# Cross-attention and a routed FFN on one core: another order for the last batch's steps and for the first maxima

## The chip, the cores and the metric

The kernel runs on one core of a Trainium2 chip. The metric is the device time of one execution in microseconds (us). The five engines are TensorE (PE, its weight loads PEld), VectorE (DVE), ScalarE (ACT), GpSimd (POOL) and SyncE (SP); each works through its own list of instructions in the order in which it was written, and they meet through semaphores.

## The reference, cut to what matters

```python
# x (8, 256, 256), ctx (8, 120, 256), 16 heads of 16, 8 experts
x = x + xattn(layernorm(x), ctx, ctx)      # q, k, v projections, masked softmax, Wo
# routed FFN on the 2048 tokens
hs = layernorm(x).reshape(-1, 256)
probs = softmax(hs @ router_w + router_b)
idx, gate = argmax(probs), probs[idx]
out = x + gate * (hs @ expert_w[idx] + expert_b[idx])
```

## The kernel before

The eight batches (B = 8, two tiles of 128 tokens each) pass through a pipeline written out by hand. Iteration i, from -1 to 7, holds the projections of batch A = i+2 (keys, values, layer norm, queries), the row maxima of batch M = i+1, the transposed scores, exponentials and values product of batch i, output projection and residual of batch C = i-1, and the routing of batch R = i-2. Each iteration is cut into slots f = 0 to 7, and every engine's list follows these slots. The maxima of a batch are two halves: PE's `mx(b, h)` writes four PSUM banks, DVE's `maxima(b, h)` reduces them (L1040), `turn_max(b)` transposes the result (L472) and ACT's `max_copy(b)` stores it, for the scores `st(b, 0)` (L485, L489). Queries are `a_queries` on PE (L419), `queries_high` on ACT (L752) and `queries_low` on DVE (L970); keys and values have the same kind of steps (`keys_high` L740, `keys_low` L945, `values` L954). Keys and values projections share one PSUM bank, so PE waits for the reader of one before it writes the other.

Routing: `c_hidden_turn`, `hidden_high` and `c_logits` give the router's logits; DVE's `route_logits` and `route_choice` pick the expert; PE's `r_ranks` counts places and DVE's `slots` gives each token its row in a DRAM table sorted by expert; POOL's `scatter(b)` writes the batch's normalised rows there with two indirect DMAs (L357). The tokens are sorted in two phases, batches 0 to 4 and batches 5 to 7. When all of a phase is scattered, `block_rows(p)` and `block_experts(p)` on DVE find where each block of 128 rows lies and which expert it has. There are 17 blocks in the first phase and 13 in the second, 30 in all.

A block passes through: SP loads it (`load_block`, L258) into one of twelve buffers, PE transposes it (L582), ACT copies it (`block_copy`, L717), PE multiplies it with its expert's bias and weights (L596, L598; `block_step(j)` on PE holds the transposes of block j and the products of block j-2), DVE adds the residual (`block_out`, L1073; `block_step(j)` on DVE is the output of block j-2), and POOL stores it with an indirect DMA (`store_block`, L362). Block j of 12 or more is loaded only when the store of block j-12 has landed. The first block of the second phase, block 17, also needs every scatter of batches 5, 6 and 7. After the last iteration these steps are interleaved by hand with what is left of batches 5, 6 and 7.

## Time and profile before

| | |
|---|---|
| median of 3 runs | 225.09 us (224.78 to 226.68) |
| profiled execution, its own time | 225.74 us |
| its span, first to last instruction | 223.8 us |
| mean granted TensorE clock | 0.968 of full speed |
| PE busy, PEld, DVE, ACT, POOL | 87%, 60%, 61%, 50%, 31% |

Rows have a start and a duration in us; "[idle before <-releaser]" is the time for which the engine waited and what ended it. "issue" is time in which the engine waited for nothing that the profile shows, "remote" a release by something that the profile doesn't show. The starts of matmuls are recorded and their ends modelled.

### The profile page before, as it was taken

The numbers are of one execution on the slowest core, as the hardware profiler recorded it, in microseconds if no ns is written. First come the engines' busy times: TensorE is split into PE (matmuls) and PEld (weight loads), VectorE is DVE, ScalarE is ACT, GpSimd is POOL, SyncE is SP. The second block draws the span as 40 slices with busy tenths as digits, with TensorE's granted clock in tenths as the row PEclk, the third lists the DMA queues.
The fourth block names the chain that finished last, engine by engine and source line by source line (L and its number), as shares of the span: only waits on it lengthen the run. The fifth ranks groups of instructions, "written<-read, shape, count | busy, mean of one in ns | idle before, by whom it ended". The sixth has DMA issues, their size and how long they took to land.

```text
span 223.8 us, 4949 instructions
## 1 busy us (share of the span) xinstructions
PE 193.8 (87%) x1652; PEld 135.0 (60%) x1652; DVE 136.2 (61%) x471; ACT 110.8 (50%) x243; POOL 69.5 (31%) x103
## 2 busy tenths in 40 slices
PE   6879896999999999999999899888799829977930
PEld 2647464666686676767767555555698708755810
DVE  4588765758668868885981973974566553232320
ACT  2556675585785676576586365275433112221200
POOL 6360810010110330221130040130445755654742
PEclk9999999999999999999999999999999976999985
DMA  6799900290000020020020020025965724975100
GB/s 206 268 322 342 366 25 3 76 309 0 3 0 0 6 97 0 1 97 0 3 96 0 3 94 3 0 97 175 280 240 187 224 81 132 307 228 152 61 15 0
DMA packets 15162, 25.18 MB, mean 113 GB/s; under 512 B 2687, under 2 KB 7070, under 8 KB 15137
## 3 DMA queue, kind: packets, MB, share of 16 engines
q1 hardware_dynamic: 11698, 16.65, 23.6%
q0 software_dynamic: 2720, 6.32, 7.5%
q10 hardware_dynamic: 720, 1.91, 2.4%
q8 instruction: 14, 0.23, 0.4%
q14 instruction: 10, 0.07, 0.1%
HBM read 14.33 MB, written 12.37 MB: 119 GB/s over the span
## 4 chain that ended last, share of the span: by engine, by line
PE 69%; DVE 12%; issue 6%; ACT 5%; DMA 2%; another core or an unknown queue 2%; POOL 1%; POOLq 1%; SPq 0%; ACTq 0%; DVEq 0%
PE ps L419 13%; PE ps L598 11%; PE ps L529 6%; PE ps L489 6%; DVE nm L1040 6%; PE ps L485 5%; PE ps L413 5%; PE ps L459 4%; PE ps L500 4%; PE ps L582 3%; PE ps L463 3%; ACT pr L724 2%; DMA ctxs<-in_ctx_dram 2%; PE ps L596 2%
## 5 line engine op out<-in xcount | busy, mean ns | idle before, releaser
L724 ACT ACTIVATE pr<-ps 120x512 f32<-120x512 f32 x64 | 33.1, 602 | 18.5 <-PE ps L489 18.5
L1040 DVE TENSOR_REDUCE nm<-ps 128x4 bf16<-128x480 f32 x64 | 37.5, 650 | 5.0 <-PE ps L463 5.0
L362 POOL DMA_INDIRECT out_dram<-ob,hb x30 | 29.6, 985 | 20.4 <-DVE ob L1073 10.3
L598 PE MATMUL ps<-ew,bT 128*128 x120 | 32.8, 398 | 0.0
L1073 DVE SCALAR_TENSOR_TENSOR ob<-ps,hb 128x256 f32<-128x256 f32 x30 | 14.2, 481 | 29.0 <-PE ps L598 19.9
L717 ACT ACTIVATE bT<-ps 128x256 f32<-128x256 f32 x30 | 11.1, 382 | 38.6 <-PE ps L582 20.5
L348 POOL TENSOR_TENSOR rs<-ve,mhalf 128x2 f32<-128x2 f32 x8 | 5.7, 708 | 75.1 <-DVE ve L922 75.1
L598 PEld LDWEIGHTS ps<-ew,bT 128*128 128x128 f32 x120 | 21.8, 201 | 1.8
L324 POOL TENSOR_TENSOR rs<-ve,mhalf 128x2 f32<-128x2 f32 x8 | 5.7, 707 | 44.9 <-DVE ve L922 41.9
L357 POOL DMA_INDIRECT rows_by_expert<-xr,slot x16 | 16.0, 1002 | 8.3 <-issue 4.2
L500 PE MATMUL ps<-pr,va 120*32 120x256 f32 x256 | 17.5, 386 | 0.7 <-ACT pr L724 0.5
L485 PE MATMUL ps<-tT,sel 128*120 128x512 bf16 x64 | 17.7, 389 | 0.4
L730 ACT ACTIVATE ou<-ps 128x512 f32<-128x512 f32 x16 | 9.6, 597 | 16.5 <-PE ps L500 16.4
L582 PE MATMUL ps<-identf,hb 128*128 128x128 f32 x60 | 12.1, 287 | 5.9 <-issue 5.9
L596 PE MATMUL ps<-ebp,oner 128*128 x30 | 11.5, 384 | 6.4 <-DVE ob L1073 3.8
L459 PE MATMUL ps<-idm,tT 128*128 128x480 bf16 x64 | 16.4, 367 | 0.6 <-ACT qH L752 0.2
L529 PE MATMUL ps<-w_nat,oT 128*128 128x256 f32 x64 | 16.0, 380 | 0.0
L419 PE MATMUL ps<-xT,w_nat 128*128 128x256 f32 x64 | 15.7, 388 | 0.0
L582 PEld LDWEIGHTS ps<-identf,hb 128*128 128x128 f32 x60 | 8.0, 149 | 10.0 <-issue 8.2
L917 DVE BATCH_NORM_STATS2 st<-xr 128x6 f32<-128x256 f32 x32 | 12.0, 418 | 2.4 <-DMA xr<-in_x_dram 2.1
L970 DVE SCALAR_TENSOR_TENSOR qL<-ps,bqk,qH 128x256 fp32r<-128x256 f32 x16 | 7.0, 478 | 9.7 <-ACT qH L752 9.7
L419 PEld LDWEIGHTS ps<-xT,w_nat 128*128 128x128 f32 x64 | 11.6, 190 | 2.0 <-ACT xT L747 0.5
(139 smaller groups left out, 362.2 us busy)
## 6 DMA issues: line engine op xcount, KB each, us to landing
hb<-rows_by_expert SPq DMA_DIRECT2D x30, 257.0 KB
rows_by_expert<-zer SPq DMA_DIRECT2D x2, 2056.0 KB, 12.1
xr<-in_x_dram SPq DMA_DIRECT2D x8, 256.0 KB, 4.7
ew<-in_expert_w_dram SPq DMA_DIRECT2D x2, 1024.0 KB, 9.5
ctxs<-in_ctx_dram ACTq DMA_DIRECT2D x1, 840.0 KB, 5.1
out_dram<-ob,hb POOLq DMA_INDIRECT x30
w_nat<-in_Wk_dram ACTq DMA_DIRECT2D x1, 256.0 KB, 3.7
w_nat<-in_Wq_dram ACTq DMA_DIRECT2D x1, 256.0 KB, 4.6
```

The costliest lines, as they stand in the source:

```text
L357: pool.indirect_dma_start(rows_d[p], bass.IndirectOffsetOnAxis(ap=slot[:, t:t + 1], axis=0), xr[:, t, :], None).then_inc(s(f"d_sc{p}"), 16)
L362: pool.indirect_dma_start(out_rows, bass.IndirectOffsetOnAxis(ap=hb[:, j % HR, C_ID:C_ID + 1].bitcast(U32), axis=0), ob[:, j % HR, :], Non ...
L419: t = pe.matmul(out_ap, l(k), r(k), start=(k == 0), stop=(k == KC - 1))
L459: pe.matmul(SC[r][:, 0:G * S], tT[:, b, 0, h * P:(h + 1) * P], idm[:, :].unsqueeze(1).to_broadcast([P, G, S]), start=True, stop=False)
L485: pe.matmul(SC[r][0:S, :], sel[:, 2 * r + e, :], tT[:, b, :, :], start=True, stop=False)
L500: t = pe.matmul(OVg[32 * j:32 * j + 32, g % 2, :], va[:, b % 3, G * g + j, :, :], pr[:, 2 * (g % 2) + j // 2, j % 2, :], start=True, stop= ...
L529: t = pe.matmul(PJk[:, h, :], oT[:, k, h * P:(h + 1) * P], w_nat[:, 3, k, :], start=False, stop=(k == KC - 1))
L582: t = pe.transpose(TURN[j % 2][:, k * P:(k + 1) * P], hb[:, j % HR, C_HN + k * P:C_HN + (k + 1) * P], identf[:, :])
L596: pe.matmul(prod, oner[:, :], ebp[:, bass.ds(e, 1), :], start=True, stop=False)
L598: t = pe.matmul(prod, bT[:, m % 3, k, :], ew[:, k, bass.ds(e, 1), :], start=False, stop=(k == KC - 1))
L724: act.activation(pr[:, r, :, :], SC[r][0:S, :], ACT.Exp, scale=SCALE).then_inc(s("a_exp"), 1)
L1040: v.tensor_reduce(nm[:, b % 2, h, :, 2 * r:2 * r + 2], SC[r][:, 0:G * S].rearrange("p (c e s) -> p c e s", c=KC, e=2), AX_X, ALU.max, nega ...
```

## The change

The edits keep all arithmetic and change the order of steps:

- At the start (i = -1), `mx(0, 1)` comes ahead of the layer-norm transposes of batch 1, `turn_max(0)` and `max_copy(0)` come ahead of batch 1's queries, and the values of batch 1 come behind its queries, on PE and on DVE. DVE's `ln1_apply(1)` goes behind `maxima(0, 0)`.
- The memsets of the bias operands `oner` and `ebp` leave `late_constants` for a function of their own, called in iteration 1, with `ebp` in four pieces.
- In the tail, the hidden turns, logits, choices, ranks and slots of batches 6 and 7 come ahead of up to two more blocks' steps on PE, ACT and DVE, and POOL's scatters of batches 6 and 7 come ahead of two and four stores.

```diff
-        NLATE = 15
+        NLATE = 12
...
-            sp.wait_ge(s("c_late"), NLATE)
+            sp.wait_ge(s("c_ebp"), 2 + E // 2)
...
-                pool.memset(oner[:, :].bitcast(F32), 0.0).then_inc(n, 1)
-                pool.memset(ebp[:, :, :].bitcast(F32), 0.0).then_inc(n, 1)
-                pool.wait_ge(n, NLATE - 3)
-                pool.memset(oner[0:2, :].bitcast(F32), 1.0).then_inc(n, 1)
+                pool.wait_ge(n, NLATE - 2)
...
+            def bias_operands():
+                n = s("c_ebp")
+                pool.memset(oner[:, :].bitcast(F32), 0.0).then_inc(n, 1)
+                for e in range(0, E, 2):
+                    pool.memset(ebp[:, e:e + 2, :].bitcast(F32), 0.0).then_inc(n, 1)
+                pool.wait_ge(n, 1)
+                pool.memset(oner[0:2, :].bitcast(F32), 1.0).then_inc(n, 1)
...
+                if i == 1:
+                    bias_operands()
...
             rsqrt2(B - 1)
-            for j in range(1, 6):
+            for j in range(1, 4):
                 store_block(j)
             scatter(B - 2)
-            for j in range(6, 9):
-                store_block(j)
+            store_block(4)
             scatter(B - 1)
-            for j in range(9, NB):
+            for j in range(5, NB):
                 store_block(j)
```

On PE at i = -1, and in the tail:

```diff
                             a_keys(A)
+                            mx(M, 1)
...
                         if i == -1:
-                            mx(M, 1)
-                            a_values(A)
+                            turn_max(M)
...
                             a_queries(A)
+                        if i == -1:
+                            a_values(A)
...
-                        if isM:
+                        if isM and i >= 0:
                             read("v_slot", R - 1)
                             turn_max(M)
...
             c_project(B - 1)
+            c_hidden_turn(B - 2)
             block_step(3)
-            c_hidden_turn(B - 2)
+            c_logits(B - 2)
             block_step(4)
-            c_logits(B - 2)
             block_step(5)
+            pe.wait_ge(s("a_hT"), B - 1)
+            r_ranks(B - 2)
+            c_hidden_turn(B - 1)
             block_step(6)
-            pe.wait_ge(s("a_hT"), B - 1)
-            c_hidden_turn(B - 1)
-            r_ranks(B - 2)
+            c_logits(B - 1)
             block_step(7)
-            c_logits(B - 1)
             block_step(8)
-            block_step(9)
-            block_step(10)
             r_ranks(B - 1)
-            for j in range(11, NB + 2):
+            for j in range(9, NB + 2):
                 block_step(j)
```

On ACT `max_copy(M)` of i = -1 moves from slot 7 to slot 3, and in the tail `hidden_high` and `gate_exp` of batches 6 and 7 each go ahead of one block copy. On DVE:

```diff
-            ln1_apply(1)
             v.wait_ge(s("d_bv"), 16)
             values(0)
...
                         if i == -1:
                             maxima(M, 0)
+                            ln1_apply(A)
                             keys_low(A)
+                            maxima(M, 1)
...
-                        if i == -1:
-                            maxima(M, 1)
-                            values(A)
...
                             queries_low(A)
+                        if i == -1:
+                            values(A)
...
             hidden_offset(B - 2)
-            block_step(0)
-            block_step(1)
             block_step(2)
             residual(B - 1)
             block_step(3)
-            block_step(4)
             hidden_offset(B - 1)
             route_logits(B - 2)
+            route_choice(B - 2)
+            block_step(4)
             block_step(5)
-            route_choice(B - 2)
+            slots(B - 2)
             block_step(6)
-            slots(B - 2)
+            route_logits(B - 1)
+            route_choice(B - 1)
             block_step(7)
-            route_logits(B - 1)
             block_step(8)
-            route_choice(B - 1)
+            slots(B - 1)
+            block_rows(1)
             block_step(9)
             block_step(10)
-            slots(B - 1)
-            block_rows(1)
-            block_step(11)
-            block_step(12)
             block_experts(1)
-            for j in range(13, NB + 2):
+            for j in range(11, NB + 2):
                 block_step(j)
```

## Rows read from the trace of the kernel before

**Rows 1.** Timeline of PE, 12 to 26 us: start, duration, line, what

```profile
13.27 0.49 PE L463 MATMUL ps<-kbH,qH 32*128 32x240 f32 x8
14.90 1.15 PE L419 MATMUL ps<-ctxs,w_nat 128*128 128x120 f32 x8 [1.14 <-DVE va L954]
18.86 1.89 PE L419 MATMUL ps<-xT,w_nat 128*128 128x256 f32 x8
20.68 0.39 PE L472 MATMUL ps<-identb,nm 128*8 128x128 bf16 x4
21.00 1.15 PE L419 MATMUL ps<-ctxs,w_nat 128*128 128x120 f32 x8
22.14 1.07 PE L485 MATMUL ps<-tT,sel 128*120 128x512 bf16 x4
24.82 1.12 PE L419 MATMUL ps<-w_nat,ctxs 128*120 128x256 f32 x4 [0.70 <-DVE kL L945]
```

**Rows 2.** Timeline of DVE, 12 to 25 us

```profile
13.05 1.47 DVE L936 TENSOR_SCALAR xn<-xr,mv,rs 128x256 f32<-128x256 f32 x2
14.77 2.34 DVE L1040 TENSOR_REDUCE nm<-ps 128x4 bf16<-128x480 f32 x4
17.99 2.35 DVE L1040 TENSOR_REDUCE nm<-ps 128x4 bf16<-128x480 f32 x4 [0.39 <-PE ps L463]
20.26 0.42 DVE L954 TENSOR_TENSOR va<-ps,bv_b 120x256 f32<-120x256 f32 x1
23.40 0.86 DVE L970 SCALAR_TENSOR_TENSOR qL<-ps,bqk,qH 128x256 fp32r<-128x256 f32 x2
24.19 0.58 DVE L945 SCALAR_TENSOR_TENSOR kL<-ps,bqk,kH 128x120 f32<-128x120 f32 x2
```

**Rows 3.** Timeline of ACT and POOL at the start

```profile
20.79 0.84 ACT L752 ACTIVATE qH<-ps,bqk 128x256 fp32r<-128x256 f32 x2 [2.22 <-PE ps L419]
...
12.17 1.80 POOL L312 MEMSET ebp<- 128x2048 f32 x1
```

**Rows 4.** Timeline of DVE, 48 to 51 us

```profile
48.09 0.73 DVE L936 TENSOR_SCALAR xn<-xr,mv,rs 128x256 f32<-128x256 f32 x2 [0.81 <-POOL rs L324]
50.87 0.88 DVE L970 SCALAR_TENSOR_TENSOR qL<-ps,bqk,qH 128x256 fp32r<-128x256 f32 x2 [2.04 <-ACT qH L752]
```

**Rows 5.** Windows of the tail: us, busy (count) of each engine, clock, DMA share, GB/s

```profile
179.70:182.42 2.72, 0.00 (x0) 0.03 (x1) 1.12 (x6) 0.39 (x1) 1.51 (x2) 0.96 0.17 60
182.42:184.79 2.37, 0.66 (x2) 0.27 (x3) 1.96 (x8) 0.38 (x1) 1.31 (x2) 0.50 0.38 146
184.79:189.12 4.33, 4.33 (x13) 3.49 (x14) 1.31 (x4) 0.77 (x2) 2.71 (x3) 0.51 0.27 80
```

**Rows 6.** The chain that ended last, 179 to 211 us

```profile
179.70 2.72 issue
182.42 0.95 PE ps L582 x2
183.80 0.99 issue
189.62 0.86 PE ps L598 x4
190.82 0.86 PE ps L598 x4
210.79 4.10 another core or an unknown queue
```

**Rows 7.** Timeline of POOL, tail: the six scatters' DMAs and some of 30 stores

```profile
165.57 0.72 POOL L348 TENSOR_TENSOR rs<-ve,mhalf 128x2 f32<-128x2 f32 x1 [1.71 <-DVE ve L922]
166.68 1.04 POOL L362 DMA_INDIRECT out_dram<-ob,hb  x1 [0.40 <-issue]
174.48 0.97 POOL L357 DMA_INDIRECT rows_by_expert<-xr,slot  x1 [0.30 <-issue]
181.81 0.97 POOL L357 DMA_INDIRECT rows_by_expert<-xr,slot  x1 [1.21 <-issue]
183.08 0.96 POOL L357 DMA_INDIRECT rows_by_expert<-xr,slot  x1 [0.30 <-issue]
217.48 0.98 POOL L362 DMA_INDIRECT out_dram<-ob,hb  x1 [0.30 <-issue]
218.76 0.98 POOL L362 DMA_INDIRECT out_dram<-ob,hb  x1 [0.30 <-issue]
```

**Rows 8.** Timelines of SP, DVE and ACT in the tail

```profile
188.13 14.60 SPq L258 DMA_DIRECT2D hb<-rows_by_expert  x13
...
181.15 0.18 DVE L1006 TENSOR_TENSOR rk<-ps,oh 128x16 f32<-128x16 f32 x1 [3.14 <-remote]
183.89 0.26 DVE L1028 TENSOR_REDUCE ra<-place 128x13 int32<-128x104 f32 x1
...
181.89 0.39 ACT L717 ACTIVATE bT<-ps 128x256 f32<-128x256 f32 x1 [6.16 <-remote]
```

**Rows 9.** Timeline of PE, 192 to 216 us: the steps after a gap

```profile
192.18 0.41 PE L582 MATMUL ps<-identf,hb 128*128 128x128 f32 x2 [0.50 <-issue]
197.13 0.38 PE L596 MATMUL ps<-ebp,oner 128*128 x1 [0.85 <-ACT bT L717]
205.87 0.38 PE L596 MATMUL ps<-ebp,oner 128*128 x1 [1.05 <-DVE ob L1073]
215.65 0.38 PE L596 MATMUL ps<-ebp,oner 128*128 x1 [2.75 <-DVE ob L1073]
```

**Rows 10.** Timeline of DVE, 166 to 171 us: routing of batch 6

```profile
166.76 0.15 DVE L1066 SCALAR_TENSOR_TENSOR nb<-mv,rs 128x2 f32<-128x2 f32 x1
167.15 0.18 DVE L977 TENSOR_TENSOR lg<-ps,rb_b 128x16 f32<-128x16 f32 x1 [0.24 <-PE ps L419]
168.12 0.17 DVE L987 TENSOR_SCALAR ixf<-ix 128x2 f32<-128x2 uint32 x1
168.87 0.35 DVE L991 TENSOR_SCALAR oh<-iota,ixf 128x8 bf16<-128x8 f32 x2
169.74 0.17 DVE L1002 RECIPROCAL xr<-sm 128x2 f32<-128x2 f32 x1
170.40 0.17 DVE L1007 TENSOR_REDUCE slot<-rk 128x2 uint32<-128x16 f32 x1
```

More of the change, by code:

```diff
@@ L175, in xattn_moe_kernel @@
         for n in ("d_w0 d_w1 d_w2 d_w3 d_e d_bqk d_mk d_bv d_bias d_z0 d_z1 d_c0 d_c1 d_sc0 d_sc1 d_ebs d_ebp "
-                  "c_pool c_late c_warm c_dve a_T a_mk a_kbH a_kbL "
+                  "c_pool c_late c_ebp c_warm c_dve a_T a_mk a_kbH a_kbL "
                   "g_r1 g_r2 p_xT p_q p_k p_v p_st p_pv p_mx p_T p_ot p_on p_op p_hT p_lg "
@@ L590, in block_step @@
                         pe.wait_ge(s("d_ebp"), 32)
-                        pe.wait_ge(s("c_late"), NLATE)
+                        pe.wait_ge(s("c_ebp"), 2 + E // 2)
                         pe.wait_ge(s("d_e"), 16 * KC)
@@ L853, in _ @@
                             keys_masked_high(A)
+                            max_copy(M)
                         if A + 1 < B:
@@ L868, in _ @@
                             out_copy(i, 1)
-                        if i == -1:
-                            max_copy(M)
                         if isA:
@@ L883, in _ @@
             block_copy(2)
+            hidden_high(B - 2)
             block_copy(3)
-            hidden_high(B - 2)
             block_copy(4)
             hidden(B - 1)
+            gate_exp(B - 2)
             block_copy(5)
-            gate_exp(B - 2)
+            hidden_high(B - 1)
             block_copy(6)
-            hidden_high(B - 1)
             block_copy(7)
-            block_copy(8)
             gate_exp(B - 1)
-            for j in range(9, NB):
+            for j in range(8, NB):
                 block_copy(j)
@@ L1114, in _ @@
                     if f == 4:
-                        if i == -1:
-                            maxima(M, 1)
-                            values(A)
                         if A + 1 < B:
```

## The prediction

> **What bounds the kernel now.** I read the chain that ended last first, then each engine's timeline at the start and in the tail, then the windows of the tail. The chain is on PE almost everywhere in the middle, where iterations repeat; an order that shifts the start of that part shifts all that follows, because nothing in it waits for anything outside. The two ends are another matter. At the start, DVE's maxima and PE alternate [rows 1, 2]. In the tail, the reader should compare two paces. PE's own pace is 1.20 us a block (L598 begins at 189.62 and at 190.82 [rows 6]); POOL's is 1.28 us a store (217.48 to 218.76 [rows 7]). Neither explains the tail, since PE has gaps: 2.72 us at 179.70, then 6.70 us in which the granted clock is 0.50 to 0.51 [rows 5, 6], and gaps before 197.13, 205.87 and 215.65 [rows 9], the last from the 4.10 us of an unknown releaser at 210.79 [rows 6]. None of PE's gaps after 176 us ends with a landed block. The second phase's loads begin at 188.13 [rows 8] and PE takes block 17 at 192.18 after a gap of 0.50 [rows 9]. So the thing that the tail's edits bring forward, the second phase's first load, wasn't what ended last.
>
> **The start.** Before, PE projected batch 1's queries at 18.86, under the second maxima of batch 0, and only `turn_max(0)` (20.68) and the keys of batch 2 (21.00) stood between those maxima and the first scores at 22.14 [rows 1]. I follow the new order with the durations of before. DVE comes free of the queries at 13.05 [rows 2]; values 0.42, so about 13.5. PE's first maxima bank is there by about 13.6 (L463 begins at 13.27, [rows 1]). First maxima 2.3: 15.9. `ln1_apply(1)`, now free of POOL's long memset, 0.73 as in [rows 4] instead of 1.47, and `keys_low(1)` 0.58: 17.2. Second maxima 2.35: 19.5. That is 0.8 earlier than before (17.99 + 2.35 = 20.3), which is the gain that the edit makes. Now its price: PE waits for them with `turn_max(0)`, 0.39: 19.9. Only then the queries of batch 1, 1.89: 21.8, against 20.8. ACT's `queries_high` 0.84 [rows 3]: 22.6. DVE's `queries_low(1)` 0.86: 23.4. `values(1)`, which now stands behind it, 0.42: 23.8. PE's keys of batch 2 share a bank with those values, wait for them, and take 1.15: 24.9. The first scores stand behind those keys on PE: 24.9 instead of 22.14, **2.7 later**. Some comes back: before, PE waited 0.70 for `keys_low(2)` behind the scores (24.82 [rows 1]), and part of that wait is now covered. Ends: 2.0 (2.7 - 0.70) and 2.7; the fourth exponential frees the last bank for the next maxima and follows the scores directly, so I take **2.3 later**. From there on the order is the old one, and the shift stays.
>
> **The bias operands.** POOL's 1.80 us memset goes from 12.17 [rows 3] to iteration 1, right behind the `rsqrt1` that releases `ln1_apply(4)` at 48.09 [rows 4]. The row at 13.05 shows what such company costs: 1.47 us for two instructions that take 0.73 at 48.09. The Trainium skill (SBUF — State Buffer, section on its two separate sides) states that GpSimd and VectorE hold a shared port pair exclusively; by it the edit moves the collision rather than removing it, which the two rows bear out. That price is up to 0.74, and behind `ln1_apply(4)` DVE idles 2.04 before its next instruction [rows 4]: nothing reaches PE, unless that cover went, when it would be 0.74. SP waits for the new memsets ahead of loading `ebp` and zeroing the second table. Both are wanted only in the tail, over 100 us later: nothing. Fewer instructions ahead of `rsqrt1(2)` on POOL: nothing, since it waited for DVE's statistics.
>
> **The tail, by engine.** Clock readings here are before's, without the shift. DVE has batch 6's choice ahead of the output of block 2. `hidden_offset(7)` stands ahead of both and waits for POOL's `rsqrt2(7)`, 165.57 + 0.72 = 166.3 [rows 7]. Then nb 0.1, `route_logits(6)` about 1.2 (167.15 to 168.3) and `route_choice(6)` about 1.05 (168.87 to 169.9) [rows 10]: 168.7. So output 2 comes at 168.7 to 169.2, some 2.2 later than before, output 3 at 169.7, `slots(6)` at about 170.0 instead of 170.57. PE asks for output 2 only at its product of block 4, about 169.2, so it loses 0 to 0.3. Batch 7's choice likewise lies under the products of blocks 5 and 6, and `r_ranks(7)` comes two steps (2.4) sooner, about 173.8. Slots at 174.8; `block_rows(1)` 2.7 (184.15 less 181.15 is 3.0, less 0.3 for the slots [rows 8]) until 177.5; output 7 at 177.8. PE needs that output for its product of block 9, which it reaches at about 176.5: it waits 1.3. Before, the same thing cost 0.99 at 183.80, where output 9 was behind `block_rows(1)` [rows 6]. Taken with the 0.3: 0 to 0.6 worse.
>
> POOL: store 1 at 166.68 as before, stores 2 and 3 behind their outputs at 169.2 and 170.5, scatter of batch 6 at 171.8 instead of 174.48, store 4 at 174.4, scatter of batch 7 at about 175.7 instead of 181.81 [rows 7]: **6 us earlier**. First load of phase two was at 188.13, 4.1 after the scatter's end at 184.04 [rows 7, 8]; the same lag from 178.0 gives 182.1. Its buffer also needs store 5, now behind the scatter: 178.3, which lands within that lag. Stores 5 to 29 follow at 1.28 at the fastest: 25 x 1.28 = 32 us from 178.2, **not before 210**, against 219.74 (218.76 + 0.98) before. So the floor of the gain in the tail is -9.6, and the other end is 0: with PE's step times and gaps as they were, PE reaches the last block when it did.
>
> **Which end.** PE's path from 182.42 to 189.12 took 6.70 for two steps of 1.20, so 4.3 too many, of which the wait for output 9 is 0.99 and the rest the halved clock [rows 5, 6]. That fall came after 2.72 without a matmul. The stop itself has no cause that the trace names: DVE's ranks at 181.15 and ACT's copy at 181.89 were both released by "remote" [rows 8] long after PE's recorded products. The same signature appears at 210.79. Since I know no cause, I assume that unexplained stops come again in the new order, perhaps at other steps, but that the clock doesn't fall for as long: the scatter, the ranks and the loads no longer meet in one place. That gives -(4.3 - 0.99) = -3.3, plus 0.3 for the waits: **-3.0**. The Trainium skill (TensorE: Matmul & The Clock Gate, Part 1) says that idleness lowers the array's clock and activity restores it, which fits the order of the rows in [rows 5], and would bring the fall back with any stop as long as this one; that is the third rival.
>
> Sum against the profiled execution: 225.74 + 2.3 - 3.0 = 225.0. The profiled time stands 0.65 above the median of the three runs, so the forecast is **224.4** (225.0 - 0.65, rounded up).
>
> **Rivals.**
> 1. *The tail reaches POOL's pace.* PE's stops belong to the old meeting of scatter and phase-two loads, and vanish or fall under POOL's backlog of stores, which begins at 178. For it: 25 stores back to back have 4 us in hand over a PE without stops, and small gaps disappear under them. Against it: the stop at 210.79 has no scatter near. Two thirds to all of -9.6 is -6.4 to -9.6; with 2.3 that is 218 to 221, middle 219.8.
> 2. *The change at the start does what its name says*, because some step of my chain overlaps which I have put in series, above all the halves of queries and values. Then 0 instead of 2.3; with -3.0 it gives 222.1.
> 3. *Slower.* PE's path through 30 blocks is unchanged, stops and halved clock included, earlier loads only wait in their buffers, and the 2.3 at the start is all that is left, with 0.3 for the wait at block 9: 225.09 + 2.6 = 227.7. It decides if PE takes block 17 well after that block has landed, as before. For it: no gap of PE in the tail ended with a load. Past it lies a worse tail, when outputs 2 and 3 starve PE and bring another fall of the clock: 229.
>
> **How the numbers follow.** Forecast 0.33, rival 1 0.27, rival 2 0.12, rival 3 with its worse form 0.28. A measurement of this kernel tells about 1% (2.25 us) from no change. Under 222.84: rival 1, most of rival 2: 0.37. Over 227.34: most of rival 3: 0.24. Between: 0.39. Range: from rival 1's middle part to rival 3, 219 to 228; the forecast's own range is 222.9 to 226.3.
>
> **What would show each step.** At the start: first L485 at about 24.9, the ones of iteration 0 some 2.3 later, and the memsets near 50 beside an `ln1_apply` of over 1 us. In the tail, less the shift: the last scatter at 175.7, the first load of phase two at 182, POOL's stores with gaps of 0.30 from 178 on if rival 1 holds; a window with the clock near 0.5 between blocks 11 and 17 if rival 3 does. The prediction is wrong on the start if L485 begins before 23; on the tail if the distance from the last `st` of batch 7 to the last store shrinks by more than 6 or grows.

## The result: 2.4% slower, and the profile after

| | before | after |
|---|---|---|
| median of the runs compared (us) | 226.27 (10 runs, 224.35 to 226.92) | 232.49 (10 runs, 229.72 to 236.59) |
| ratio after / before | | 1.0236, 95% interval 1.0183 to 1.0289 |
| the profiled execution (us), its span | 225.74, 223.8 | 235.15, 233.2 |
| first scores, L485 / L491 (us) | 22.14 | 29.52 |
| first block turn, L582 / L588 (us) | 158.75 | 167.57 |
| from there to the start of the last product's first matmul (us) | 56.9 | 57.5 |
| from there to the last store (us) | 60.0 | 60.6 |

The forecast was 224.4 with a range of 219 to 228; the change is slower than its far end. The ratio compares only the executions within 1.5% of the fastest of their kernel, so it is not the quotient of the two medians. The profiled execution lies 2.7 us above the median of its runs; its mean granted clock, 0.962, is about the middle of theirs (0.944 to 0.982). I read three places. The first is PE's timeline at the start of the kernel after (start, duration, line, what; in brackets the idle time and its releaser). It answers to [rows 1].

```profile
11.81 1.99 PE L425 MATMUL ps<-xT,w_nat 128*128 128x256 f32 x8
22.06 0.59 PE L478 MATMUL ps<-identb,nm 128*8 128x128 bf16 x4 [2.01 <-DVE nm L1044]
22.58 3.78 PE L425 MATMUL ps<-xT,w_nat 128*128 128x256 f32 x8
28.54 1.15 PE L425 MATMUL ps<-ctxs,w_nat 128*128 128x120 f32 x8 [0.53 <-DVE va L958]
29.52 1.03 PE L491 MATMUL ps<-tT,sel 128*120 128x512 bf16 x4
...
44.21 0.39 PE L478 MATMUL ps<-identb,nm 128*8 128x128 bf16 x4 [1.87 <-DVE nm L1044]
44.52 1.77 PE L425 MATMUL ps<-ctxs,w_nat 128*128 128x120 f32 x8
46.09 1.91 PE L491 MATMUL ps<-tT,sel 128*120 128x512 bf16 x4
```

And the windows over the slow stretch (us, busy and count of PE, PEld, DVE, ACT, POOL, granted clock, DMA share, GB/s):

```profile
22.06:24.00 1.94, 1.94 (x7) 1.48 (x8) 1.05 (x6) 1.20 (x2) 0.76 (x2) 0.50 1.08 389
24.00:26.40 2.40, 2.40 (x7) 1.92 (x6) 0.80 (x2) 0.00 (x0) 2.06 (x6) 0.50 1.06 358
26.40:28.50 2.10, 1.60 (x4) 0.73 (x3) 1.21 (x3) 1.60 (x4) 1.90 (x4) 0.66 0.72 251
```

The chain is the one that the prediction drew: transposes of the maxima, batch 1's queries, the wait for `va`, the keys, the scores. What it didn't draw is the clock. PE idled 2.01 us for the second maxima, and then the granted clock was 0.50, the 1.2 GHz level; the queries took 3.78 us where [rows 1] have 1.89. The lower level came once more behind the idle of 1.87 us at 44.21, where the kernel before, after an idle of 1.88 us at the same step, kept the upper one. Of the 7.38 us by which the first scores are later, 2.45 lie ahead of the change: the first queries began at 11.81 and not at 9.36, as the warm-up matmuls took longer in this execution (1.91 us for four at 8.61, against 1.03 at 7.21 before, though the rows of the granted clock read 1.00 in both). That leaves 4.93, the forecast's 2.7 and 2.2 of clock. From the second scores of iteration 1 to the last scores the shift is 8.8 us and constant, 1.4 more than at the first scores, for the second fall.

The second place is iteration 1, where the bias operands are now. POOL's and DVE's timelines:

```profile
56.96 1.93 POOL L321 MEMSET ebp<- 128x512 f32 x4
...
56.92 2.44 DVE L940 TENSOR_SCALAR xn<-xr,mv,rs 128x256 f32<-128x256 f32 x2 [0.81 <-POOL rs L329]
```

Two instructions of DVE took 2.44 us beside four memsets, against 0.73 without them [rows 4]. PE's shift against before doesn't move there: the cover held.

The third place is the tail. First POOL, then DVE and ACT, then PE and SP; they answer to [rows 7, 8].

```profile
187.13 0.97 POOL L362 DMA_INDIRECT rows_by_expert<-xr,slot  x1 [2.27 <-DVE slot L1011]
188.40 0.96 POOL L362 DMA_INDIRECT rows_by_expert<-xr,slot  x1 [0.30 <-issue]
...
196.10 0.98 POOL L367 DMA_INDIRECT out_dram<-ob,hb  x1 [0.30 <-issue]
199.94 0.98 POOL L367 DMA_INDIRECT out_dram<-ob,hb  x1 [2.86 <-DVE ob L1077]
...
189.21 0.26 DVE L1032 TENSOR_REDUCE ra<-place 128x13 int32<-128x104 f32 x1
198.65 0.88 DVE L1077 SCALAR_TENSOR_TENSOR ob<-ps,hb 128x256 f32<-128x256 f32 x2 [3.53 <-PE ps L604]
...
198.71 0.66 ACT L723 ACTIVATE bT<-ps 128x256 f32<-128x256 f32 x2 [3.26 <-PE ps L588]
...
190.11 0.38 PE L602 MATMUL ps<-ebp,oner 128*128 x1 [1.84 <-DVE ob L1077]
192.70 1.91 PE L604 MATMUL ps<-ew,bT 128*128 x4
196.26 1.03 PE L604 MATMUL ps<-ew,bT 128*128 x4
...
197.12 16.37 SPq L258 DMA_DIRECT2D hb<-rows_by_expert  x13
```

The scatter of batch 7 starts its second DMA at 188.40, 20.8 us behind the first block turn, against 24.3 before: 3.5 us earlier and not 6. It opens a run of eight indirect DMAs with 0.30 us between them, 187.13 to 196.10, because the stores from block 5 on had been held behind it. And the first load of phase two comes at 197.12, 29.6 us behind the first turn, against 29.4 before. The lead of the scatter is gone by then. The third thing to see is 198.65 and 198.71: DVE and ACT, which wait for different completions of PE, both resume at the same moment, each with two instructions at once, when PE had begun its last product 2.4 us earlier, at 196.26. That is the unexplained stop of the prediction. The windows of the tail, answering to [rows 5], have the lower level again, for some 3.4 us ((1 - 0.91) and (1 - 0.75), times two, of 5 us each), against 6.7 before:

```profile
187.57:192.57 5.00, 2.49 (x13) 1.74 (x12) 3.36 (x13) 0.38 (x1) 3.78 (x5) 0.91 0.51 171
192.57:197.57 5.00, 4.93 (x22) 3.93 (x21) 0.48 (x1) 0.77 (x2) 3.60 (x4) 0.75 0.37 109
```

### The profile page after: what moved, and what is told of

Same layout as the page of the kernel before. It is cut to its first block, busy times and chain, and to the rows that moved or that the text cites. A ratio compares the mean times of both kernels' runs of the same rounds, so it can differ in the third digit from the quotient of the medians.

```text
span 233.2 us, 4949 instructions
## 1 busy us (share of the span) xinstructions
PE 201.1 (86%) x1652; PEld 138.3 (59%) x1652; DVE 137.1 (59%) x471; ACT 110.8 (48%) x243; POOL 69.4 (30%) x106
## 3 DMA queue, kind: packets, MB, share of 16 engines
q10 hardware_dynamic: 720, 1.91, 2.4%
## 4 chain that ended last, share of the span: by engine, by line
PE 71%; DVE 11%; ACT 6%; issue 5%; DMA 2%; POOLq 1%; POOL 0%; SPq 0%; ACTq 0%
PE ps L425 15%; PE ps L604 12%; PE ps L495 6%; PE ps L535 6%; PE ps L491 6%; DVE nm L1044 6%; PE ps L465 4%; PE ps L506 4%; PE ps L419 4%; ACT pr L730 4%; PE ps L588 4%; PE ps L469 3%; PE ps L602 3%; DMA ctxs<-in_ctx_dram 2%; PE ps L519 1%
## 5 line engine op out<-in xcount | busy, mean ns | idle before, releaser
L604 PE MATMUL ps<-ew,bT 128*128 x120 | 31.7, 387 | 0.0
L604 PEld LDWEIGHTS ps<-ew,bT 128*128 128x128 f32 x120 | 21.3, 196 | 1.7
L491 PE MATMUL ps<-tT,sel 128*120 128x512 bf16 x64 | 18.6, 404 | 0.4
L465 PE MATMUL ps<-idm,tT 128*128 128x480 bf16 x64 | 17.2, 368 | 1.1 <-DVE nm L1044 0.4
L425 PE MATMUL ps<-xT,w_nat 128*128 128x256 f32 x64 | 17.6, 422 | 0.0
L588 PE MATMUL ps<-identf,hb 128*128 128x128 f32 x60 | 12.1, 287 | 3.8 <-issue 3.8
L425 PEld LDWEIGHTS ps<-xT,w_nat 128*128 128x128 f32 x64 | 12.6, 208 | 2.5 <-ACT xT L753 0.5
L588 PEld LDWEIGHTS ps<-identf,hb 128*128 128x128 f32 x60 | 7.8, 147 | 8.0 <-issue 6.4
```

Source lines behind the costliest of these rows:

```text
L425: t = pe.matmul(out_ap, l(k), r(k), start=(k == 0), stop=(k == KC - 1))
L465: pe.matmul(SC[r][:, 0:G * S], tT[:, b, 0, h * P:(h + 1) * P], idm[:, :].unsqueeze(1).to_broadcast([P, G, S]), start=True, stop=False)
L491: pe.matmul(SC[r][0:S, :], sel[:, 2 * r + e, :], tT[:, b, :, :], start=True, stop=False)
L588: t = pe.transpose(TURN[j % 2][:, k * P:(k + 1) * P], hb[:, j % HR, C_HN + k * P:C_HN + (k + 1) * P], identf[:, :])
L604: t = pe.matmul(prod, bT[:, m % 3, k, :], ew[:, k, bass.ds(e, 1), :], start=False, stop=(k == KC - 1))
```

## The experiments

Ratios are to the kernel before, from runs on the same chip in the same session; its median was 226.31 in the first, 225.4 in the second, 226.09 in the third, 224.26 in the fourth, 225.76 in the last. "T" is the time since the first block turn of the same profile, so that the tail can be compared by itself.

**The start alone** (`e1_start_only`): the hunks of the four start orders and nothing else.

> The kernel before with the start's edits alone (the bias memsets and the tail as before). The chain on record says 2.3 us more than before. The rival that the trace of after suggests: the order also leaves PE without work for about 2 us at 20 us, the granted clock halves while batch 1's queries run (3.73 us for them instead of 1.89), and the cost is 4 to 7 us, that is all of what the change lost. In the profile: first scores' L485 2.7 us later than before if the clock stays, about 5 us later if it falls.

229.69 us, ratio 1.0184 (1.0115 to 1.0252). PE's timeline:

```profile
19.83 0.39 PE L472 MATMUL ps<-identb,nm 128*8 128x128 bf16 x4 [2.02 <-DVE nm L1041]
20.14 1.99 PE L419 MATMUL ps<-xT,w_nat 128*128 128x256 f32 x8
24.31 1.15 PE L419 MATMUL ps<-ctxs,w_nat 128*128 128x120 f32 x8 [1.31 <-DVE va L955]
25.30 1.03 PE L485 MATMUL ps<-tT,sel 128*120 128x512 bf16 x4
```

Here the same idle of 2.02 us brought no fall: the queries took 1.99. So this profile gives the chain alone. First block turn at 161.73 against 158.75, less 0.21 by which the first queries were late: **2.77 us**. The ratio's 1.84% is 4.2 us; its interval, 2.6 to 5.7 us, holds the 2.77 as well, so what the falls add on average isn't shown.

**The tail alone** (`e2_tail_only`): the tail's hunks on all engines, nothing else.

> The kernel before with the tail's edits alone. The forecast's working says 3.0 us less than before; its rival 1 says 6 to 10 less; its rival 3, and the trace of after, in which the last store moved by about as much as the tail's first block, say no change, 0 to 1 us more. In the profile: the second phase's last scatter well before 181.8 in all theories; the last store at 217 if the working holds, at 219 to 220 if nothing was won.

228.22 us, ratio 1.0129 (1.0072 to 1.0186). Last store at T 62.5, before 60.0. The tail orders cost time by themselves. By windows of 5 us, the granted clock was low for 6.8 us between T 15 and 40 in this profile, for 6.9 in that of before. But in the second profile of the changed kernel (`e4_after_again`, below) it never fell there, and the last store came at T 62.0 all the same: the loss isn't the clock's. Over all the profiles of this study it is the same: the last store comes at T 58.4 to 60.0 in the four with the old tail (before, start alone, and two below), at 60.6 to 62.5 in the five with the new one (after, this one, and three below).

**Idle matmuls in PE's gap** (`e3_after_fill`) and **the changed kernel once more** (`e4_after_again`).

```
                             a_x_turn(A)
+                            if i == -1:
+                                for _ in range(8):
+                                    pe.matmul(OV[:, :], warm[:, 0:P], warm[:, :], start=True, stop=True)
```

> The changed kernel with eight idle matmuls (128 x 512, bf16, into a bank that nobody reads yet) on PE between the transposes of batch 1 and the first transposes of maxima. They compute nothing that is used. If the halved clock is the larger part of the start's loss, it is gone: queries of batch 1 near 1.9 us instead of 3.7 and the time 2 us or more under the changed kernel's, and less scatter between runs. If the chain alone costs, the time is the changed kernel's to within 0.5 us.

> The changed kernel once more, on the same chip as the three others, for sums: if start and tail are independent, its distance from before is that of the start's edits alone plus that of the tail's alone, to within 1 us; if the tail's gain needs or loses something by the start's order, the sum misses it by more. Its queries of batch 1 show whether the halved clock at about 22 us comes in every execution.

231.92 us, ratio 1.0221 (1.0144 to 1.0297), and 232.26 us, 1.0204 (1.0135 to 1.0272). With the fill the queries took 2.00 us at 21.90, and the start was 2.77 us longer as in the start alone; without it they took 3.33 at 20.15, and the start was 5.65 longer. The fill was expected to win 2 us or more if the fall is the larger part of the loss; the medians are 0.3 apart. And as the queries were slow in only two of the three profiles that have the bare gap, one filled profile without a fall doesn't show that the fill prevents it. The second run was also meant for the sum: start and tail alone add up to 3.1% on this chip, the changed kernel lost 2.0% on it, which is 2.5 us less and misses the mark of 1 us, though the intervals just allow it.

**The mixed start** (`e5_mixed_start`): bias operands moved, both maxima early, but batch 1's values and queries ahead of the transposes of the maxima as before; the tail of before. **The same start in the changed kernel** (`e13_mixed_after`).

```
-                        if i == -1:
-                            mx(M, 1)
-                            a_values(A)
+                        if i == -1:
+                            a_values(A)
```

> The kernel before with the bias operands moved and, at the start, both maxima of batch 0 taken one behind the other (its second first scores ahead of them), but with batch 1's values and queries in their old place ahead of the transposes of the maxima; the tail is that of before. Theory A (the start's loss is the order of TensorE's queue: batch 1's queries behind the transposes of the maxima, which wait for VectorE's second maxima): the loss of 2.8 us that the start alone showed goes, the first scores of the loop begin within 0.5 us of before's 22.14, ratio 0.995 to 1.003. Theory B (the loss is VectorE's: the second maxima ahead of batch 1's key and query sides delay those, wherever the transposes stand): scores 1.5 to 3 us later, ratio 1.007 to 1.015, and a fall of the clock may still come with it.

> The changed kernel with batch 1's values and queries put back ahead of the transposes of the maxima on every engine; everything else of the change, the tail too, stays. Theory A (the start's loss is the place of batch 1's queries, and it adds to the tail's): 3.3 to 5 us faster than the changed kernel (ratio 1.020 to 1.024), so 227 to 229, ratio 1.004 to 1.014, about what the tail edits alone showed less 0.7. Theory B (start and tail interact, or the falls of the clock come whatever stands in the gap): 230 or more, ratio over 1.017.

224.36 us, ratio 0.9957 (0.9918 to 0.9996), and 227.41 us, ratio 1.0119 (1.0076 to 1.0162). In the first the queries stand at 18.14 and cover the wait:

```profile
18.14 1.97 PE L426 MATMUL ps<-xT,w_nat 128*128 128x256 f32 x8
20.04 0.39 PE L479 MATMUL ps<-identb,nm 128*8 128x128 bf16 x4
21.50 1.07 PE L492 MATMUL ps<-tT,sel 128*120 128x512 bf16 x4
```

The idle of 2.0 us is gone, and with it the whole loss. The cut shows PE alone; values, queries and `max_copy` are back in their old places on DVE and ACT too, so what is shown is the place of batch 1's values and queries against the transposes, and PE's queue is where the wait stood. In the changed kernel the same edit is worth 1.2% (1.0236 to 1.0119), 2.6 us where 3.3 to 5 were expected, and what stays is the tail's 1.2 to 1.3%.

**The bias operands alone** (`e16_bias_only`).

> The move of the bias operands alone, everything else as before. Step of the prediction (nothing at the start, as VectorE's idle 2.04 us covers the memsets there, and nothing at i = 1): ratio 0.998 to 1.002, the first scores within 0.2 us of before. Rival (the memsets at the start held VectorE through the port it shares with GpSimd): first scores 0.5 to 0.8 us earlier, ratio 0.996 to 0.999, and that would be the gain that the kernel with the mixed start showed.

225.10 us, ratio 1.0028 (0.9992 to 1.0064). In its profile DVE's row at the start is

```profile
12.82 0.73 DVE L943 TENSOR_SCALAR xn<-xr,mv,rs 128x256 f32<-128x256 f32 x2
```

against 1.47 [rows 2], and the first scores begin at 21.17: 0.97 earlier, of which 0.23 lie ahead of it, so 0.74. The rival was right about the start, though not about the time: 0.74 us would be 0.9967, and the interval ends at 0.9992; where it went is open. The mixed start's first scores were 0.48 earlier by the same measure (21.50, and 0.16 less for what lies ahead), so its early maxima gained nothing on top of it.

**Block rows behind two outputs** (`e6_tail_rows_later`) and **GpSimd's old order** (`e7_tail_old_pool`), both on the tail alone.

```
             slots(B - 1)
-            block_rows(1)
             block_step(9)
             block_step(10)
+            block_rows(1)
```

> The tail edits alone, but with the block rows of phase two behind the two outputs that follow them on VectorE. Theory A (the tail lost because outputs 7 and 8 stand behind 3 us of row arithmetic, so TensorE waits 1.8 us and its clock falls to half for the next 6 us): TensorE's wait at 181 us is under 0.5 us, the clock stays at 1.0 or falls for a shorter time, and the run is 1.5 to 3 us faster than the tail edits alone (228.2), so about 225.5 to 226.5, ratio 0.996 to 1.003. Theory B (the tail is set by stores and loads or by TensorE's own stops, not by this wait): within 0.7 us of the tail edits alone, ratio 1.008 to 1.016.

> The tail edits alone on TensorE, ScalarE and VectorE, with GpSimd's old order (scatter 6 behind store 5, scatter 7 behind store 8). Theory A (VectorE's and TensorE's order costs it): no change against the tail edits alone, 227.5 to 229, ratio 1.006 to 1.018. Theory B (stores 4 and 5 held behind the scatters keep buffers and rows back): back to the kernel before or better, 225 to 226.5, ratio 0.994 to 1.003, with load 16 back near 16 us after the first block turn (20.5 with the tail edits).

227.02 us, ratio 1.0101 (1.0061 to 1.0140), and 226.87 us, 1.0108 (1.0051 to 1.0166). Neither order alone is the cause; the intervals overlap that of the tail alone. (The second kernel's profile has its last store at T 60.0, as before, but its median is no better.) In the first, PE's wait of 1.84 for the output was gone and block 12 was turned 3 us earlier, yet nothing was left of it, and the profile says why. POOL's last store of its run of eight, DVE, ACT and PE, whose turns and product had begun 4 to 5 us before:

```profile
186.98 0.98 POOL L362 DMA_INDIRECT out_dram<-ob,hb  x1 [0.30 <-issue]
...
189.44 0.88 DVE L1069 SCALAR_TENSOR_TENSOR ob<-ps,hb 128x256 f32<-128x256 f32 x2 [6.23 <-remote]
...
189.49 0.66 ACT L714 ACTIVATE bT<-ps 128x256 f32<-128x256 f32 x2 [5.38 <-remote]
...
184.14 0.38 PE L581 MATMUL ps<-identf,hb 128*128 128x128 f32 x2
184.48 1.03 PE L597 MATMUL ps<-ew,bT 128*128 x4
185.34 0.38 PE L581 MATMUL ps<-identf,hb 128*128 128x128 f32 x2
190.17 0.58 PE L595 MATMUL ps<-ebp,oner 128*128 x1 [4.45 <-ACT bT L714]
190.54 1.91 PE L597 MATMUL ps<-ew,bT 128*128 x4
```

The stop took all that the earlier work had gained, 6.23 us on DVE, and the clock fell behind it.

**A fixed expert** (`e8_fixed_expert`): `e = m % E` on the kernel before, no table read into PE's registers.

> The kernel before with each block's expert taken as the block's number modulo 8, a constant, in place of the number read into TensorE's registers from VectorE's table every four blocks; so it leaves out the choice of the expert, and its products are those of other experts. Theory A (TensorE's stops of about 3 us in the tail, after which VectorE and ScalarE go on at the same moment, come with the register loads and the addresses worked out from them): they shorten or go, and the run is 4 to 10 us faster, ratio 0.95 to 0.98. Theory B (they have another cause): two or more such stops stay and the gain is under 2 us, ratio 0.99 to 1.0.

224.29 us, ratio 0.9961 (0.9923 to 0.9998). The gain is of the size that theory B gave, and between T 30 and 35 PE was busy for 0.97 us of 5, while DVE waited 4.31 and ACT 3.92: the stops aren't made by register loads on PE.

**What the stops have in common.** I counted in all profiles the moments in the tail at which DVE and ACT resume within 0.16 us of each other, after 0.8 and 1.2 us of idle time or more. In the 17 kernels with all 30 stores there are 41. At 39 of them POOL's last indirect DMA had begun 1.4 to 2.9 us before, at the other two 0.7 and 0.9. The eleven with the longest waits of DVE, 3.4 to 6.2 us, all stand behind a run of five or more with 0.3 us between them; the 24 behind shorter runs have 3.0 at most. All six profiles with POOL's new order, all stores and no pauses have the run of eight, and behind it waits of 3.4 to 6.2. Of the others, the bias operands alone have a run of seven and a wait of 3.4 behind it, and the tail with GpSimd's old order one of eleven and a wait of 4.5. That alone proves nothing, as POOL itself pauses when outputs don't come. So the stores were changed. (The count leaves out stops of DVE alone, such as the wait of 3.68 us that ended at 214.91 before and is the prediction's unknown releaser of 4.10.)

**Half of the stores** (`e9_half_stores`, `e10_half_stores_tail`): stores of odd blocks left out, on the kernel before and on the tail alone. They leave out half of the output rows, and with the stores the waits of SP and DVE for those stores to land.

```
             def store_block(j):
+                if j % 2:
+                    return
```

> The kernel before without the stores of odd blocks: it leaves out half of the output rows, so GpSimd never issues more than three indirect DMAs behind one another from the first turn on. Theory A (TensorE's completions reach VectorE and ScalarE late, 2 to 6 us, when GpSimd has issued five or more indirect DMAs back to back; in every profile such a stop ended 1.5 to 2.4 us behind the last of such a run): the stops at 179 to 181, 191 to 196 and 203 to 205 us shrink to under 1 us, and the run is 5 to 10 us faster, ratio 0.955 to 0.98. Theory B (the stops come from TensorE itself, or from its own instructions): they stay, and only the last wait for a store goes, 0 to 2 us faster, ratio 0.99 to 1.0.

> The tail edits alone, without the stores of odd blocks (half of the output rows left out). Theory A (the tail edits lost because they put scatter 7 and the stores held behind it into one run of eight indirect DMAs, under which TensorE's completions come late): with the run gone the edits do what they were meant to, and this is 1 to 3 us faster than the kernel before with half its stores. Theory B (the order of the block steps on TensorE and VectorE costs it, whatever GpSimd does): this stays 1.5 to 3 us slower than the kernel before with half its stores.

216.24 us, ratio 0.9575 (0.9517 to 0.9632), and 214.78 us, 0.9491 (0.9436 to 0.9547). Windows of ten microseconds from T 40, of the tail alone with all stores, and of these two (columns as above):

```profile
198.48:208.48 10.00, 7.71 (x40) 6.04 (x41) 2.87 (x7) 2.19 (x7) 5.33 (x6) 1.00 0.60 175
```

```profile
198.50:208.50 10.00, 9.71 (x55) 8.07 (x54) 3.55 (x9) 2.84 (x8) 3.04 (x5) 1.00 0.33 97
```

```profile
200.08:210.08 10.00, 9.71 (x54) 7.96 (x53) 3.77 (x9) 2.57 (x7) 3.92 (x4) 1.00 0.24 86
```

PE is busy for 9.71 of 10 us and not 7.71 (the kernel before has 8.36 in the same stretch, the mixed start 9.51). One stop is left in each, with a DVE wait of 1.3 and 1.6 us. The last product begins at T 50.6 and 49.5, against 56.9 before and 58.9 with the tail alone. And the tail's edits now **gain**: 1.5 us in the medians, 1.1 in T. The intervals of the two ratios overlap a little; the means of six times each differ by 1.5 us, give or take 1.3, so the gain is just clear of noise. Its mechanism is there too. With half of the stores and the old tail the first load of phase two is what PE waits for, at block 17:

```profile
189.93 0.69 PE L586 MATMUL ps<-identf,hb 128*128 128x128 f32 x2 [3.73 <-DMA hb<-rows_by_expert]
```

With the new tail that wait is gone, and in the kernels that have all stores and no pauses on POOL no gap of PE in the tail ends with a landed block. The second DMA of the last scatter and SP's loads of phase two, with the tail alone and all stores:

```profile
179.30 0.96 POOL L357 DMA_INDIRECT rows_by_expert<-xr,slot  x1 [0.31 <-issue]
...
188.03 12.11 SPq L258 DMA_DIRECT2D hb<-rows_by_expert  x11
```

and with half of the stores:

```profile
179.63 0.96 POOL L359 DMA_INDIRECT rows_by_expert<-xr,slot  x1 [0.30 <-issue]
...
184.90 15.00 SPq L260 DMA_DIRECT2D hb<-rows_by_expert  x13
```

From the end of the scatter to the first load: 7.8 us under the run of stores, 4.3 without it, 4.1 before. The difference is SP's own sequencer: its load of the table of rows follows the scatter's end by 2.6 and 2.8 us, and from there to the first block load it took 5.1 and 1.5. Its register instructions for the addresses of the loads, in the same order (ns: shortest, median, longest):

```profile
L253 SPq FUSED_REGOPS  x30: 3/150/711, 150.6 to 203.7; - x30
```

```profile
L253 SPq FUSED_REGOPS  x30: 80/147/173, 152.2 to 199.2; - x30
```

The median is the same; in the first, two of 0.71 stand at 184.4 and 185.2, followed up to the second block load by other register instructions of 0.69 to 0.71, and the second has none.

Could the waits that went with the odd stores explain the gain instead? The traces speak against it. At every stop by the count above DVE was at a block under 12, which waits for no store, or at one whose store of twelve blocks before had been issued 12.9 us or more ago.

**Pauses on GpSimd** (`e11_paused_tail`, `e12_paused_before`).

```
             def store_block(j):
+                if j >= 8 and j % 4 == 0:
+                    pool.wait_ge(s(f"d_o{(j - 1) % HR}"), 16 * ((j - 1) // HR + 1))
```

> The tail edits alone, with a wait on GpSimd ahead of stores 8, 12, 16, 20, 24 and 28 until the store before has landed; nothing left out. Theory A (long runs of indirect DMAs hold back TensorE's completions): the stop that ended at 189.5 us shortens from some 3.5 us to under 1.5, TensorE's last product comes 2 to 4 us earlier, and as GpSimd's own pauses of about 2.3 us each cost part of it the time is 225.5 to 227.5, ratio 0.996 to 1.006, against 1.013 without pauses. Theory B (the runs don't matter): only the pauses' cost is seen, 228 to 231, ratio 1.012 to 1.03.

> The kernel before with the same six waits on GpSimd. Theory A: its stops in 190 to 205 us shorten, 223 to 225.5, ratio 0.988 to 1.0. Theory B: 225.5 to 229, ratio 1.0 to 1.016.

232.36 us, ratio 1.0315 (1.0251 to 1.0379), and 233.32 us, 1.0324 (1.0259 to 1.0390): slower than either theory's range for each, and my price for the pauses was too low. The last product did come earlier with the tail alone, T 54.1 against 58.9, as theory A had it, but on the kernel before only 56.2 against 56.9; and the last store came at T 66.7 and 68.6, far behind it. With six pauses POOL's queue is the bound; on the kernel before PE even waited 6.26 us for block 17 to land. These two decide nothing on the stops.

**Half of the rows of every store** (`e14_half_rows`) and **half of the stores with GpSimd kept busy** (`e15_half_stores_fill`).

```
-  ap=hb[:, j % HR, C_ID:C_ID + 1].bitcast(U32), axis=0), ob[:, j % HR, :], None,
+  ap=hb[0:64, j % HR, C_ID:C_ID + 1].bitcast(U32), axis=0), ob[0:64, j % HR, :], None,
```

> The kernel before with every one of its 30 stores, but each writing 64 of its block's 128 rows (half of the output rows left out). Theory A1 (TensorE's late completions go with the number of indirect DMAs in a row): the stops stay and the run is within 2 us of the kernel before, ratio 0.99 to 1.003. Theory A2 (they go with the descriptors or the bytes): the stops shrink as with half of the stores, ratio 0.955 to 0.98; GpSimd's 0.98 us for one store would then fall too.

> As the kernel with half of its stores (half of the output rows left out), but with a memset of some 1.3 us on GpSimd in the place of each store left out, so that GpSimd is as busy as before and the pace of its queue stays. Theory A (indirect DMAs in a row hold back the completions, not a busy GpSimd): the stops stay away and TensorE's last product comes as early as with half of the stores, near 50.6 us behind the first block turn (56.9 before); 216 to 220, ratio 0.957 to 0.973. Theory B (a busy GpSimd, or its pace alone, is what cost the 10 us): the last product at 55 us or later, ratio 0.985 to 1.0.

225.52 us, ratio 1.0046 (1.0009 to 1.0083): half the bytes and rows change nothing, four stops stay, with waits of DVE of 2.6 to 3.4 us. 220.32 us, ratio 0.9835 (0.9805 to 0.9865): the last product began at T 50.4, as with half of the stores, and the one stop left had a DVE wait of 1.0. So, by the profiles, it is the number of indirect DMAs that POOL issues, not their bytes and not a busy POOL. By the times that last point is weaker: the profiled execution, 217.82, is the fastest of six, four of which took 220.2 to 220.7, and the ratio keeps 1.7% of the 4.3% that half of the stores won, nearer to the forecast of the theory of a busy POOL (0.985 to 1.0) than to the other (0.957 to 0.973). A busy POOL may cost part of it; that stays open.

**Memsets between stores** (`e17_gap3`, `e18_gap2`), with the mixed start and all stores.

```
             def store_block(j):
+                if j and j % 3 == 0:
+                    pool.wait_ge(s("c_idle"), j // 3 - 1)
+                    pool.memset(idle[:, :], 0.0).then_inc(s("c_idle"), 1)
```

> The kernel with the mixed start (224.4, ratio 0.996), with a memset of some 0.7 us on GpSimd ahead of every third store; nothing left out. Theory A (any other work between the indirect DMAs lets TensorE's completions through): no stop over 1 us behind a store in the tail, the last product 51 to 53 us behind the first block turn; GpSimd's queue of 34 indirect DMAs at 1.28 us and ten memsets ends near 56 to 58 us instead of 60, ratio 0.975 to 0.99. Theory B (only a lower number of indirect DMAs over the whole tail does it, by whatever path): stops as before and GpSimd's queue longer by up to 9 us, ratio 0.998 to 1.02.

> The same with a memset of some 0.3 us ahead of every second store. Theory A: as the other, ratio 0.975 to 0.99. Theory A with a pause that must be long: stops stay, ratio 0.995 to 1.01. Theory B: 0.998 to 1.02.

224.66 us, ratio 0.9911 (0.9867 to 0.9956), and 225.75 us, 0.9971 (0.9926 to 1.0016). The first is the fastest kernel of this study that leaves nothing out, faster than before and by 3.2% than the changed kernel. Its profile has no stop by the count above and its last product at T 53.5; the second has two stops and 56.5. But the mixed start without memsets (0.9957) had no stop in its profile either, and the intervals of the three overlap. The interval of the first reaches into theory A's forecast and not into B's, that of the second the other way round, and also into what was said for pauses that are too short (0.995 to 1.01). That spacing helps is likely and not shown.

## Why the prediction was wrong, step by step

**Term by term.** The forecast's sum was +2.3 for the start, 0 for the bias operands and -3.0 for the tail. Moved alone, they measured +4.2 (2.77 in a profile without a fall of the clock), no change clear of noise, and +2.9. The tail's term, with the wrong sign, is the larger error.

**What bounds the kernel now: half right.** It said that the load of phase two wasn't what ended last, and that PE's gaps were, with no cause known. Both hold. The mistake was to go on to a gain from them.

**The start: right chain, one term missing.** L485 was forecast 2.7 later with 0.35 regained; the chain alone cost 2.77 with nothing regained. Missing was the price of the new gap. The prediction named it ("PE waits for them with `turn_max(0)`"), never sized it, and so never asked what a gap of 2.0 us does to the clock. It cost 2.2 us and 1.4 more by iteration 1 in the profile of after, 2.9 in the second profile of the changed kernel, nothing in the start alone. The +1.84% of the start alone, 4.2 us, would be the 2.8 and 1.4 of falls, but its interval doesn't tell that from 2.8. The Trainium skill (TensorE: Matmul & The Clock Gate, Part 1) ties the level to recent activity and calls the moment of a change variable from run to run. The traces agree with the second point: an idle of 2.01 to 2.02 us at this step was followed by the lower level in two profiles and by the upper in one.

**The bias operands: mis-sized.** Forecast 0, measured -0.74 at the start when moved alone, because the cover of 2.04 us stands in iteration 1 and not at 13.05, where nothing hid DVE's 1.47. In the changed kernel it isn't to be had, as `ln1_apply(1)` no longer stands beside the memset there. The Trainium skill (SBUF — State Buffer, section on its two separate sides) has GpSimd and VectorE exclude each other on the port they share; 0.73, 1.47 and 2.44 us for the same two instructions, by what POOL did beside them, agree.

**The tail: the step that failed.** "I assume that unexplained stops come again in the new order, perhaps at other steps, but that the clock doesn't fall for as long: the scatter, the ranks and the loads no longer meet in one place." They come again, and longer, and no term of the sum stood for that. The edit holds the stores from block 5 on behind the last scatter, which makes a run of eight indirect DMAs (six is the longest in the profile of before), and the stop behind it took 3.4 to 6.2 us. That the run makes the stop longer is likely and not shown: what is shown is that the same edits lose with all stores and gain with half of them. As for the clock, it was low for less time in the two profiles of the changed kernel (3.4 us and none, against 6.9 between T 15 and 40) and for as long in the tail alone (6.8); the last store was later in all three, so the term for the clock could not carry the forecast. Instead of -3.0 the tail alone gave +2.9 by its ratio and +2.5 in T. "The same lag" of 4.1 us from scatter to load failed as well: 7.8, so that the 3.5 us by which the scatter came earlier (not 6) reached no load. And the price of output 7 behind `block_rows(1)`, forecast 1.3, was 1.84.

**The rivals.** The third was the right one in kind: the earlier scatter reached no product of PE, the stops stayed, and the start's loss came on top. Its place for the worse form, outputs 2 and 3, was wrong, and its 229 too low, as both ends cost more than it had. The first rival had POOL's backlog from 178 on in its hand and gave it the wrong sign: the gaps didn't disappear under the backlog, and most of them went when half of the stores did.

**The sum.** Start alone +1.84%, tail alone +1.29%, bias +0.28%: together 3.4%, against 2.36% for the change. Each has an interval of 0.4 to 0.7% to either side, which leaves the two sums compatible; inside the changed kernel the place of the queries is worth 1.2%, and the 1.19% that stay are the tail alone's 1.29%.

## What to carry to other kernels

When what one engine completes reaches two others late and in the same instant, look at an engine that has no part in it; here it was GpSimd's queue of indirect DMAs, and only leaving out half of them showed it. Before moving an operation ahead, write down the idle time that it opens on TensorE, and price it at both levels of the clock. And an edit that holds small steps back behind an urgent one also packs them together: ask what the packed run does.

## What the runs showed of the hardware

- While GpSimd issued indirect DMAs 1.28 us apart, completions of TensorE reached VectorE and ScalarE late and then two at a time, with waits of up to 3.0 us in shorter runs and up to 6.2 in runs of five or more; and register instructions of SyncE with a median of 0.15 us took up to 0.71. Half of the DMAs, 15 in the place of 30, left one such wait, of 1.3 or 1.6 us, and took 9.6 us off the kernel; half of the rows of each took nothing away. By what path it happens is open, and so is why some stops, as that of the kernel before which ended at 196.4, stand behind a run of one.
- An idle of 2.0 us of TensorE at one step was followed by the 1.2 GHz level in both profiles of the changed kernel and not in that of the start alone, whose order there is the same; one of 1.9 us was so in the changed kernel and not in the kernel before.
- An indirect DMA of 64 rows kept GpSimd for 0.91 us, one of 128 rows for 0.98.
